# Rotation partners by transfer in place of swapped projections, in a transformer block on one core

**Profiler page.** One profiled execution on the slowest core, in us unless ns is written; L12 is line 12 of the kernel. 1 busy time (PEld: TensorE's weight loads), 2 busy tenths in 40 slices (PEclk: granted clock), 3 DMA queues, 4 the chain that ended last, 5 costly groups with the idle time before them and its releaser, 6 DMA issues.

```text
span 394.4 us, 9452 instructions
## 1 busy us (share of the span) xinstructions
PE 363.6 (92%) x2989; PEld 205.1 (52%) x2989; DVE 304.1 (77%) x706; ACT 242.1 (61%) x479; POOL 152.5 (39%) x221
## 2 busy tenths in 40 slices
PE   4676898999999999999999999998999999999995
PEld 3531343444544444445444444433458888888883
DVE  2699868889889898898898988899365667666652
ACT  3200457678777786787777867878664455454542
POOL 7647216427346165273372562801302112222100
PEclk9955579999999999999999999999999999999998
DMA  6916103033032131230321312300000000000001
GB/s 182 284 49 206 35 1 96 22 76 81 24 89 60 33 93 25 68 93 7 86 65 28 93 40 53 88 7 3 9 2 0 27 27 0 27 27 27 27 12 43
DMA packets 35365, 21.79 MB, mean 55 GB/s; under 512 B 3200, under 2 KB 34960, under 8 KB 35216
## 3 DMA queue, kind: packets, MB, share of 16 engines
q1 hardware_dynamic: 35344, 21.52, 20.4%
HBM read 4.99 MB, written 2.11 MB: 18 GB/s over the span
## 4 chain that ended last, share of the span: by engine, by line
PE 75%; DVE 8%; ACT 8%; issue 4%; DMA 2%; POOL 2%; ACTq 1%; POOLq 0%; DVEq 0%; SPq 0%
PE OT L1024 13%; PE S L1012 13%; PE S L1131 8%; PE S L1132 8%; PE PA L967 7%; PE S L989 4%; PE PB L1036 4%; DVE NMAX L682 3%; ACT PT L492 3%; PE PA L1051 2%; ACT OTS L497 2%; PE PA L977 2%; PE S L1121 2%; PE PB L1140 2%; PE PB L1141 2%
## 5 line engine op out<-in xcount | busy, mean ns | idle before, releaser
L492 ACT ACTIVATE PT<-S 128x512 f32<-128x512 f32 x256 | 145.9, 600 | 54.6 <-PE S L1012 53.3
L682 DVE TENSOR_REDUCE NMAX<-S 128x2 f32<-128x512 f32 x256 | 166.3, 685 | 12.6 <-PE S L989 10.0
L989 PE MATMUL S<-ST 64*128 64x256 bf16 x512 | 96.5, 290 | 2.2 <-DVE NMAX L682 2.1
L1012 PE MATMUL S<-ST 64*128 64x256 bf16 x512 | 93.3, 278 | 4.0 <-ACT PT L492 2.2
L1024 PE MATMUL OT<-PT,VS 128*32 128x256 f32 x1024 | 82.7, 396 | 0.5 <-ACT PT L492 0.5
L1012 PEld LDWEIGHTS S<-ST 64*128 64x128 bf16 x512 | 31.7, 95 | 72.5 <-issue 36.6
L813 DVE SCALAR_TENSOR_TENSOR LO<-S,HI 128x512 fp32r<-128x512 f32 x64 | 41.7, 686 | 34.8 <-ACT HI L568 34.0
L341 POOL TENSOR_TENSOR QK<-TURNED 128x512 f32<-128x512 f32 x14 | 17.7, 1267 | 107.9 <-DVE TURNED L675 107.9
L568 ACT ACTIVATE HI<-S 128x512 fp32r<-128x512 f32 x60 | 32.8, 605 | 37.9 <-PE S L1132 37.9
L1131 PE MATMUL S<-HI,W 128*128 128x512 f32 x128 | 51.6, 403 | 0.0
L1132 PE MATMUL S<-LO,W 128*128 128x512 f32 x128 | 50.5, 394 | 0.0
(11 more groups left out here) (116 smaller groups left out, 477.0 us busy)
## 6 DMA issues: line engine op xcount, KB each, us to landing
ST<-QKP SPq DMA_DIRECT2D x96, 128.0 KB, 2.5
out<-OUT SPq DMA_DIRECT2D x8, 256.0 KB, 2.1
X<-in_x SPq DMA_DIRECT2D x1, 1024.0 KB, 8.8
GA<-gate_rows SPq DMA_DIRECT2D x1, 1024.0 KB, 5.2
ST<-MROW SPq DMA_DIRECT2D x16, 64.0 KB, 2.0
ST<-NOROW SPq DMA_DIRECT2D x12, 64.0 KB, 2.1
ROPE<-in_rope SPq DMA_DIRECT2D x1, 512.0 KB, 4.7
X<-in_x SPq DMA_DIRECT2D x1, 512.0 KB, 6.2
```

The lines of the kernel that those rows point to most:

```text
L492: act.activation(PT[:, h % (2 * QUAD), :, :], S2[h % 2][:, :, :], ACT.Exp).then_inc(exp_ready, 1)
L682: dve.tensor_reduce(NMAX[:, b.pair, :, h % 2, h // 2], S1[s1_bank(h)][:, :, :], AX.X, ALU.max, negate=True).then_inc(max_ready, 1)
L989: ins = pe.matmul(S1[s1_bank(h)][:, t, :], rows[:, 0, t * LANES:(t + 1) * LANES], rows[:, 1, :], start=True, stop=True)
L1012: ins = pe.matmul(S2[h % 2][:, t, :], rows[:, 1, t * LANES:(t + 1) * LANES], rows[:, 0, :], start=True, stop=True)
```

**Starting point.**

- time, median of 3 runs: 396.16 us (395.57 to 397.88)
- the profiled execution: 396.53 us, its span 394.4 us
- TensorE matmul busy: 363.6 us (92%)
- VectorE busy: 304.1 us (77%); in the stretch 82 to 242 us, 142.5 of 160 us
- ScalarE busy: 242.1 us (61%)
- GpSimd busy: 152.5 us (39%)
- transfers of QKP to ST, 128 KB: 2.5 us from issue to landing (median)
- transfers of MROW to ST, 64 KB: 2.0 us (median)
- weight load of the k projection waiting for VectorE's multiply of q: 0.41 us per batch, 4.1 us over 10

**Computes.**

```python
mod = (silu(c) @ wmod).reshape(16, 6, 1, 128)
sa, ca, ga, sb, cb, gb = ...                     # shifts, scales and gates of the two halves
h = layernorm(x) * (1 + ca) + sa
q, k, v = h @ w_q.T, h @ w_k.T, h @ w_v.T        # 16 heads of 8
tr, ti = q[..., 0::2], q[..., 1::2]              # the same for k
q = stack([tr * cos - ti * sin, tr * sin + ti * cos], -1)
att = softmax(q @ k.T / sqrt(8))
x = x + ga * ((att @ v) @ w_o.T)
h = layernorm(x) * (1 + cb) + sb
x = x + gb * ffn(h)                              # 256 -> 512 -> 512 -> 128, relu * 2 between
```

**Change tried.** For batches 3 to 15 TensorE projects only the plain halves of q and k, in one block into PA. VectorE multiplies them with cosines and with sines in one instruction, reading PA twice by a broadcast. Four transfers on SyncE's queue bring the sine products of the rotation partners to their places (SWAPPED), and GpSimd subtracts SWAPPED where it added the second half. For this the order of the dimensions over the partitions is another, in the weights and in the table, so that partners lie 32 partitions apart. Batches 0 to 2 keep both halves. Statistics and layer norm of a batch are made one iteration sooner (four ahead in place of three), in GpSimd's order ahead of the rotation. Four iterations of each loop are written out in place of looped.

```diff
-PE_AT = dict(values=(4, 6, 8, 9, 13, 15), turn_x=7, q=8, k=9, v=11, ...
+PE_AT = dict(values=(4, 6, 8, 9, 13, 15), turn_x=7, qk=8, v=11, ...
-DVE_AT = dict(y0=4, y1=7, q=8, k=9, split=8, add=15)
+DVE_AT = dict(y0=4, y1=7, turn=8, split=8, add=15)
 # SyncE
+            def swap(b):
+                wait(sp, turned_k, b.count(1, 1))
+                for at, source in ((0, 32), (32, 0), (64, 96), (96, 64)):
+                    sp.dma_start(SWAPPED[at:at + 32, :, :], TURNED[source:source + 32, :, SEQ:2 * SEQ]).then_inc(swapped, 16)
             def iteration(b):
                 if b.plus(3).exists() and (b.known is None or b.known + 3 >= RING):
                     clear_max_rows(b.plus(3))
+                if b.plus(3).exists():
+                    swap(b.plus(3))
                 if b.plus(1).exists():
                     max_rows(b.plus(1))
                 if b.plus(3).exists():
                     whole_stack(b.plus(3))
 # GpSimd
+            def rotated(b, dst):
+                if b.known in (0, 1, 2):
+                    return pool.tensor_tensor(dst, TURNED[:, :, 0:SEQ], TURNED[:, :, SEQ:2 * SEQ], ALU.add)
+                return pool.tensor_tensor(dst, TURNED[:, :, 0:SEQ], SWAPPED[:, :, :], ALU.subtract)
             def rotate_and_split(b):
-                wait(pool, turned_k, b.count(1, 1))
+                if b.known in (0, 1, 2):
+                    wait(pool, turned_k, b.count(1, 1))
+                else:
+                    wait(pool, swapped, b.count(64, -2 * 64))
...
             def iteration(b):
-                if b.plus(3).exists():
-                    layer_norm(b.plus(3))
                 if b.plus(-1).exists():
                     gate_weights(b.plus(-1))
+                if b.plus(4).exists():
+                    layer_norm(b.plus(4))
                 if b.plus(3).exists():
                     rotate_and_split(b.plus(3))
...
 # VectorE
+            def turn_qk(b):
+                wait(dve, k_ready, b.count(1, 1))
+                wait(dve, sum_ready, b.count(1, 0))
+                wait(dve, part1, b.count(1, 0))
+                qk = PA[:, :].rearrange("p (a t) -> p a t", a=2).unsqueeze(2).to_broadcast([LANES, 2, 2, SEQ])
+                dve.tensor_tensor(TURNED[:, :, :].rearrange("p a (r t) -> p a r t", r=2), qk,
+                                  ROPE[:, :, :].rearrange("p a (r t) -> p a r t", r=2), ALU.mult).then_inc(turned_k, 1)
             def iteration(b):
                 tail, prep = b.plus(-1), b.plus(3)
-                if prep.exists():
-                    statistics(prep)
+                ahead = b.plus(4)
+                if ahead.exists():
+                    statistics(ahead)
...
-                        if h == DVE_AT["q"]:
-                            turn_q(prep)
-                        if h == DVE_AT["k"]:
-                            turn_k(prep)
+                        if h == DVE_AT["turn"]:
+                            turn_qk(prep)
...
+                if n == 9:
+                    measure(Batch(0, 3))
 # TensorE
+            def project_qk(b):
+                wait(pe, hT_ready, b.count(1, 1))
+                for a, w in enumerate((WQ, WK)):
+                    ins = pe.matmul(PA[:, a * SEQ:(a + 1) * SEQ], w[:, 0, :], HT[:, :], start=True, stop=True)
+                ins.then_inc(k_ready, 1)
...
-                        if h == PE_AT["q"]:
-                            project(prep, "q", WQ, q_ready, hT_ready, prep.count(1, 1))
-                        if h == PE_AT["k"]:
-                            project(prep, "k", WK, k_ready, turned_q, prep.count(1, 1))
+                        if h == PE_AT["qk"]:
+                            project_qk(prep)
 # all engines
-            with pe.Fori(0, 3) as turn:
+            with pe.Fori(0, 2) as turn:
                 for j in range(RING):
                     iteration(Batch(turn, 1 + j))
-            for b in range(13, BATCHES - 1):
+            for b in range(9, BATCHES - 1):
                 iteration(Batch(0, b))
```

More of the change, by code:

```diff
@@ L24 @@
 LEAD = 7
-PE_AT = dict(values=(4, 6, 8, 9, 13, 15), turn_x=7, q=8, k=9, v=11, turn_max=11, turn_y0=3, turn_y1=7, turn_y_back=10, out=15)
+PE_AT = dict(values=(4, 6, 8, 9, 13, 15), turn_x=7, qk=8, v=11, turn_max=11, turn_y0=3, turn_y1=7, turn_y_back=10, out=15)
 ACT_AT = dict(normalise=4, modulate=7, copy_v=13, copy_ot0=9, copy_ot1=1, copy_mt=11, copy_yt=10)
 FIRST_AT = dict(turn=2, blocks=(6, 7, 10, 11))
-DVE_AT = dict(y0=4, y1=7, q=8, k=9, split=8, add=15)
+DVE_AT = dict(y0=4, y1=7, turn=8, split=8, add=15)
 class Batch:
@@ L111, in adaln_block @@
         TURNED = sb("TURNED", [LANES, 2, 2 * SEQ])
+        SWAPPED = sb("SWAPPED", [LANES, 2, SEQ])
         QK = sb("QK", [LANES, 2, SEQ])
@@ L175, in adaln_block @@
         stack_ready = [sem(f"stack_ready{n}") for n in range(RING)]
+        swapped = sem("swapped")
         mrows_ready = [sem(f"mrows_ready{n}") for n in range(RING)]
@@ L304, in _ @@
             iteration(Batch(0, 0))
-            with sp.Fori(0, 3) as turn:
+            with sp.Fori(0, 2) as turn:
                 for j in range(RING):
                     iteration(Batch(turn, 1 + j))
-            for b in range(13, BATCHES):
+            for b in range(9, BATCHES):
                 iteration(Batch(0, b))
@@ L336, in layer_norm @@
                 pool.tensor_tensor(LN[:, 3, :], LN[:, 2, :], LN[:, 1, :], ALU.mult).then_inc(ln_ready, 1)
+            def rotated(b, dst):
+                if b.known in (0, 1, 2):
+                    return pool.tensor_tensor(dst, TURNED[:, :, 0:SEQ], TURNED[:, :, SEQ:2 * SEQ], ALU.add)
+                return pool.tensor_tensor(dst, TURNED[:, :, 0:SEQ], SWAPPED[:, :, :], ALU.subtract)
             def rotate_and_split(b):
-                wait(pool, turned_k, b.count(1, 1))
+                if b.known in (0, 1, 2):
+                    wait(pool, turned_k, b.count(1, 1))
+                else:
+                    wait(pool, swapped, b.count(64, -2 * 64))
                 wait(pool, part3, b.count(1, 0))
-                pool.tensor_tensor(QK[:, :, :], TURNED[:, :, 0:SEQ], TURNED[:, :, SEQ:2 * SEQ],
-                                   ALU.add).then_inc(sum_ready, 1)
+                rotated(b, QK[:, :, :]).then_inc(sum_ready, 1)
                 first_part(b)
@@ L357, in first_part @@
                 wait(pool, s2_ready, b.count(HEADS, -(RING - 1) * HEADS))
-                pool.tensor_tensor(QKP[b.pair][:, :, 0, :], TURNED[:, :, 0:SEQ], TURNED[:, :, SEQ:2 * SEQ],
-                                   ALU.add).then_inc(part1, 1)
+                rotated(b, QKP[b.pair][:, :, 0, :]).then_inc(part1, 1)
             def second_part(b):
@@ L405, in _ @@
             constants(3)
+            layer_norm(Batch(0, 3))
             iteration(Batch(0, 0))
@@ L408, in _ @@
             pool.wait_ge(ga_loaded, 16)
-            with pool.Fori(0, 3) as turn:
+            with pool.Fori(0, 2) as turn:
                 for j in range(RING):
                     iteration(Batch(turn, 1 + j))
+            for b in range(9, 13):
+                iteration(Batch(0, b))
             pool.wait_ge(ffn_loaded, 48)
@@ L546, in _ @@
             iteration(Batch(0, 0))
-            with act.Fori(0, 3) as turn:
+            with act.Fori(0, 2) as turn:
                 for j in range(RING):
                     iteration(Batch(turn, 1 + j))
-            for b in range(13, BATCHES - 1):
+            for b in range(9, BATCHES - 1):
                 iteration(Batch(0, b))
@@ L719, in iteration @@
                 tail, prep = b.plus(-1), b.plus(3)
-                if prep.exists():
-                    statistics(prep)
+                ahead = b.plus(4)
+                if ahead.exists():
+                    statistics(ahead)
                 for h in range(HEADS):
                     m = b.plus(1 + (h + LEAD) // HEADS)
-                    if prep.exists() and h == 0:
-                        wait(dve, bn_ready, prep.count(TILES, TILES))
+                    if ahead.exists() and h == 0:
+                        wait(dve, bn_ready, ahead.count(TILES, TILES))
                     if m.exists():
                         maximum(m, (h + LEAD) % HEADS)
-                    if prep.exists() and h == 0:
-                        aggregate(prep)
+                    if ahead.exists() and h == 0:
+                        aggregate(ahead)
                     if tail.exists():
@@ L906, in _ @@
             iteration(Batch(0, 0))
-            with dve.Fori(0, 3) as turn:
+            with dve.Fori(0, 2) as turn:
                 for j in range(RING):
                     iteration(Batch(turn, 1 + j))
-            for b in range(13, BATCHES - 1):
+            for b in range(9, BATCHES - 1):
                 iteration(Batch(0, b))
@@ L1244, in rope_table @@
     for p in range(LANES):
-        d = p % 64 // (HEADS // 2)
+        d = p % 32 // (HEADS // 2) * 2 + p % 64 // 32
         for s, scale in enumerate((1.0 / np.sqrt(HEAD_DIM), 1.0)):
@@ L1261, in plain_and_swapped @@
```

(2 more changed lines are left out.)

**Effect.** Change in run time: -0.35%.

The kernel after takes 394.54 us (median of 20 executions, 392.31 to 398.74) against 395.85 us for the kernel before (20 executions, 394.62 to 398.59). The ratio is 0.9965, 95% interval 0.995 to 0.998: 0.35% faster.

What follows compares the result with a forecast made beforehand. TensorE, 92% busy, set 15.65 us per batch; late swaps, MROW and stack would hold the new period at 14.95. 13 x (15.65 - 14.95) = 9.1 us less, plus 0.6 at the start: net 8.5, 387.7 us, range 381 to 396.

Steps and rivals of the forecast that it cites:

- TensorE sets the pace and gives up 1.3 us per batch: Attention stage: TensorE, busy 92%, sets 15.65 us per batch; without one projection block it would need 14.35 us.
- a block of 1.13 us and a wait of 0.4: TensorE, per batch: four matmul records of the removed projection block, and the wait for the first multiply ahead of it.
- SyncE's queue and the stack hold the period at 14.95 us: Attention stage, changed batches: swaps delay MROW and the last stack transfer, so a batch was expected to take 14.95 us.
- two bounds, 14.7 and 15.2: Period per batch from when TensorE wants the stack and MROW: 14.7 to 15.2 us.
- Thirteen batches give this gain: Attention stage, batches 3 to 15: 13 x (15.65 - 14.95) = 9.1 us less.
- The start costs 0.6 us: Start: statistics of batch 3 move into VectorE's opening, adding about 0.6 us.
- The strongest way to the other side: Swaps take 1.5 us longer, the period becomes 16.2 us and the kernel 403 us; chance of slower 0.12.

**Why the prediction was wrong.**

The forecast was 387.7 us; measured were 394.54 us. The direction and the mechanism of the steady stage were right, the size was not. The main cause: two transfers came late, and nearly all of the gain was waited away, above all in the first iterations and at the end of the attention stage, which the forecast did not look at. With the swaps, the wait for them and the rotation's partners left out, and VectorE's split of the maxima moved out of the rotation's way, the kernel took 383.9 us, 12.4 us less than the kernel before on the same chip (some 1.2 of it is the shorter loop, see below). With the swaps in SyncE's queue, but not waited for, it took 389.4: 5.5 us for MROW's place behind them. The kernel after took 394.5: 5.1 us more for the later rotation and stack. (In those two runs VectorE's split of the maxima stood ahead of its multiply, so the parts are exact only as far as that move is free; no run shows the kernel after with that move alone.)

- **TensorE sets the pace and gives up 1.3 us per batch.** Largely right. Without swaps a batch took 14.69 us, against 15.67 before: 0.98 us of the 1.3. The forecast's own terms, a block of 1.13 us and a wait of 0.4, add up to 1.5 and not to 1.3.
- **SyncE's queue and the stack hold the period at 14.95 us**, the middle of two bounds, 14.7 and 15.2. Nearly right: measured 15.05 us over ten batches, an average in which waits of 0.73 us for MROW and 1.24 us for the stack in two of the batches are hidden. The swaps were issued in 2.6 us and landed in 2.0 each (median), the rotation began 4.1 us behind the multiply (4.5 were forecast), and MROW was issued 0.67 us after its data was there. The gain of a batch was 0.61 us where 0.70 was forecast.
- **Thirteen batches give this gain.** This step failed. Ten did, those from the 4th to the 14th issue of MROW's transfer, of which there is one per batch, and they gave 6.1 us. The steady period was applied to the whole stage, ends and all, and the ends took back 5.4 us: 1.7 ahead of the 4th issue, 3.0 between the 14th and the 15th, 0.75 behind.
- **The start costs 0.6 us.** Mis-sized, and for another reason. At the first MROW issue the kernel after was 0.3 us behind (41.66 against 41.38), so the moved statistics had cost no more than that by then. TensorE was 1.2 us ahead when MROW was filled in the first iteration, and 1.3 us behind two iterations later. The swaps held MROW's issue back by 1.15 us behind its data (57.83 and 58.98). It then landed 3.2 us after its issue, not the median 2.0, TensorE waited 1.90 us for it, and the granted clock was 0.61 in the four us behind. In the kernel before the same transfer was slow too, 2.9 us, but it left at once, TensorE waited 1.01 us, and the clock stayed at 1.00. That the place in the queue makes the difference is shown by the two runs above: without swaps the 4th MROW issue came at 87.19 us and the clock stayed at 1.00, with swaps issued but unused it came at 92.72, as in the kernel after (92.58). Why this one transfer lands late in both kernels stays open; one fetch of instructions was in the DMA engines beside it in either.
- **The end was not looked at.** Iteration 13 of the attention stage prepares no further batch, so TensorE reaches head 9 of that iteration sooner, while the stack of batch 15 has gone the long way through swap, rotation and queue. TensorE waited 2.28 us for it, and the clock then fell to 0.50. Three of the 4.4 us won by then were lost: the lead over the kernel before was 4.5 us ahead of this stall and 1.8 behind it, and 0.7 at the end of the span. With the swaps issued but unused, and so the stack early, the 14th and 15th issues of MROW were 13.06 us apart in place of 16.5, and no such wait stood there: the late stack is the cause.
- **The strongest way to the other side, swaps 1.5 us slower, 403 us.** It did not occur in the steady part; single late transfers did.

The loop, of which the forecast said nothing, matters too. The kernel before with only four more batches written out took 395.27 us, ratio 0.9963 (0.9947 to 0.9979), as much as the whole change (0.9965). Writing out all batches in the kernel after gave 0.9945 (0.9917 to 0.9972), which can't be told from it. The new rotation by itself may thus have brought nothing; the intervals don't settle the share.

The layer norm four ahead was needed: with it back at three ahead, behind the rotation, the kernel took 442.0 us, since normalisation, projection, swaps and rotation then form one circle of about 19 us per batch.

The gain can be had. With turn, modulation, projection, multiply and values one head earlier, and the normalisation left in place, the kernel took 388.0 us, ratio 0.979 (0.975 to 0.982): matmul waits for MROW fell from 3.8 to 1.7 us and for the stack from 3.9 to 0.7. The same move makes the kernel before slower, 400.6 us (with VectorE's split moved out of the rotation's way; 421.1 without), so it wins by making room for the swaps. Moving the normalisation along undoes the gain (394.8 us).

**What to carry to other kernels.**

When work leaves the busiest engine and a transfer comes in, follow the transfer's result and whatever queues behind it to the place where the busy engine next needs them, in the first and the last iterations as well as in a steady one. Here single transfers landed up to 1.7 us later than their median of 2.0 us, and in the steady part TensorE used MROW some 0.2 us after it had landed, so a late one could reach TensorE. Then look for a place one slot earlier for the new chain, and move only what is in the chain. Check also what runs beside the GpSimd instructions that have moved.

**What the runs showed of the hardware.**

- Short VectorE instructions with operands in SBUF wait for a GpSimd instruction on SBUF that has started. On 32 elements per partition they took 1.18 to 1.27 us in place of 0.18 and 0.19, and ended within 0.05 us of GpSimd's. In the kernel without swaps this made 428.8 us of what was 383.9 with the split moved out of the way; in the kernel before, one head earlier, it made 421.1 of 400.6. VectorE's first cast of the split, just ahead of GpSimd's start, took its usual 0.17. This agrees with the Trainium skill, "SBUF — State Buffer", section "SBUF: two separate sides", which says that the two engines share a pair of ports, held by one of them for a whole instruction.
- A transfer of 64 KB between partitions of SBUF took 2.0 us (median) from issue to landing, single ones up to 3.7, and each issue held SyncE's queue for 0.6 us. Four of them cost 2.6 us of queue time and 4.1 us of delay.
- ScalarE at 60% busy had no free 0.55 us at that place: MROW's issue put there held an exponential up by 0.67 to 0.75 us in each of ten batches, and the kernel took 400.1 us.
- After a stall of 2.3 us TensorE's granted clock was 0.50 for some 6 us (255 to 261), and eight matmuls took 1.08 us in place of 0.64. What the clock cost by itself no run separates: the lead over the kernel before fell by another 1.1 us from the stall to the end of the span.
